# A graph-attention layer on one core: start-up orders set anew, TensorE fed in its gaps, first blocks on other banks, the first column tile closed over two blocks

### Which function is being tuned?

```python
def gnn(x, adj, W, a):                     # x: 4096x128, adj: 4096x4096 of 0/1
    h = x @ W
    s1, s2 = h @ a[:128, 0], h @ a[128:, 0]
    e = leaky_relu(s1[:, None] + s2[None, :], 0.2)
    p = softmax(where(adj > 0, e, -9e15), axis=1)
    return elu(p @ h)

h = maximum(layernorm(x), 0)
out = x + gnn(h, adj, W, a)
```

### What does the change do?

It touches orders, places and counts; the results are the same. On VectorE the factor split `split(1)` goes from behind `aggregate(3)` to behind `aggregate(4)`, both `c_copy` go behind `low`, and the read-back of group 6 goes away (ScalarE now reads all eight groups). On ScalarE the `deviations` come earlier, the last four read-backs come behind `g_high(1)`, and `sanitise(0, 2)` behind all of them and the second `factors`. The minimum is taken of three groups instead of four, turned behind the product of group 4 instead of group 5. TensorE gets 30 instead of 24 start-up transposes, and three stretches of 6, 14 and 10 matmuls of constants around the first groups. The first four blocks are summed on banks 0, 1, 6, 7 first, which h does not use, and on 2, 3, 4, 5 later. The first column tile closes over its last two blocks (`LAST0`) instead of four.

```diff
     GB0 = 4
+    LOW_AT = 4
     LAST = 4
-    WARM = 24
+    LAST0 = 2
+    WARM = 30
+    WARM_TURN = (6, 14, 10)
...
-        H_DVE = (6,)
-        RUN_GROUPS = G // 2
+        RUN_GROUPS = 3
+        EARLY_BANKS, LATE_BANKS = (0, 1, 6, 7), ((2, 3), (4, 5))
...
+            def keep_warm(n):
+                for _ in range(n):
+                    nc.tensor.matmul(ps[:, 6, 0:P], tiny[:, :], tiny[:, :], start=True, stop=True)
...
+            keep_warm(WARM_TURN[0])
             turn(0)
+            keep_warm(WARM_TURN[1])
...
                 if g >= 2:
-                    wait_h(pe, g - 1)
+                    pe.wait_ge(h_act, g - 1)
+                if g == LOW_AT + 2:
+                    pe.wait_ge(bias_ready, 1)
...
+                if g == 1:
+                    keep_warm(WARM_TURN[2])
...
-                if g == 5:
+                if g == LOW_AT:
                     pe.wait_ge(low_ready, 1)
...
-                    for jb in range(T - LAST, T):
+                    for jb in range(T - (LAST0 if first else LAST), T):
...
-            wait_h(pe, G - 1)
+            pe.wait_ge(yT_ready, G)
             for jb in range(GB):
-                products(0, True, jb, range(0, HB))
+                products(0, True, jb, EARLY_BANKS)
+            pe.wait_ge(h_act, G)
...
             for jb in range(GB, GB0):
-                products(0, True, jb, range(0, HB))
-            wait_h(pe, G)
+                products(0, True, jb, EARLY_BANKS)
             for jb in range(GB0):
-                products(0, True, jb, range(HB, HB + 2))
+                products(0, True, jb, LATE_BANKS[0])
...
             for jb in range(GB0):
-                products(0, True, jb, range(HB + 2, ST))
+                products(0, True, jb, LATE_BANKS[1], True)
...
             deviations(0)
-            act.wait_ge(w_in, 32)
-            nc.scalar.activation(square[:, :], wT_sb[:, :], ACT.Square, accum_out=norm2[:, :]).then_inc(norm_ready, 1)
             deviations(1)
             rectify(0)
             deviations(2)
             rectify(1)
+            act.wait_ge(w_in, 32)
+            nc.scalar.activation(square[:, :], wT_sb[:, :], ACT.Square, accum_out=norm2[:, :]).then_inc(norm_ready, 1)
             read_h(0)
+            deviations(3)
             read_h(1)
             act.wait_ge(h_act, 2)
             factors(slice(0, ST))
             rectify(2)
-            deviations(3)
+            deviations(4)
             rectify(3)
             read_h(2)
-            deviations(4)
+            deviations(5)
+            rectify(4)
             sanitise(0, 0, True)
-            rectify(4)
-            deviations(5)
+            rectify(5)
             read_h(3)
-            rectify(5)
+            rectify(6)
             sanitise(0, 1, True)
-            read_h(4)
-            rectify(6)
-            read_h(5)
+            rectify(7)
             act.wait_ge(bias_ready, 1)
...
-            rectify(7)
             g_high(0)
             g_high(1)
+            read_h(4)
+            read_h(5)
+            read_h(6)
+            read_h(7)
+            act.wait_ge(h_act, G)
+            factors(slice(ST, T))
             sanitise(0, 2, True)
-            read_h(7)
-            factors(slice(ST, T))
...
             aggregate(3)
-            split(1, slice(0, ST))
             moments(6)
             shifts(3)
             normalise(4)
             aggregate(4)
+            split(1, slice(0, ST))
             moments(7)
...
             normalise(6)
-            c_copy(0)
             shifts(5)
             normalise(G - 1)
...
             nc.vector.tensor_reduce(low[:, :], hs[:, 0:RUN_GROUPS * GT, NS2], AX.X, ALU.min).then_inc(low_ready, 1)
+            c_copy(0)
             c_copy(1)
...
             weights(0, 0, True)
-            read_h(6)
+            weights(0, 1, True)
             g_low(0)
-            weights(0, 1, True)
             g_low(1)
```

More of the change, by code:

```diff
@@ L180, in gat_kernel @@
         h_act = sem("h_act")
-        h_dve = sem("h_dve")
         ysum_ready = sem("ysum_ready")
@@ L242, in gat_kernel @@
         DVE_TILES = [1, 1, 1, 1, 1, 1, 1, 3]
-        H_DVE = (6,)
-        H_ACT = tuple(g for g in range(G) if g not in H_DVE)
-        RUN_GROUPS = G // 2
+        RUN_GROUPS = 3
+        EARLY_BANKS, LATE_BANKS = (0, 1, 6, 7), ((2, 3), (4, 5))
         block = ctx.enter_context(nc.Block())
@@ L254, in h_tiles @@
         def h_tiles(g):
[L256 to L264, removed]
+            v = ps[:, 2 + 2 * (g % 2):4 + 2 * (g % 2), 0:2 * HC].rearrange("p b (k c) -> p b k c", k=2)
+            return hs[:, g * GT:(g + 1) * GT, 0:HC].rearrange("p (b k) c -> p b k c", k=2), v
         def chosen(eng):
@@ L385, in _ @@
             nc.tensor.matmul(ps[:, 7, 0:2], wT_sb[:, :], a_sb[:, :], start=True, stop=True).then_inc(wa_mm, 1)
+            pe.wait_ge(consts_ready, 1)
+            keep_warm(WARM_TURN[0])
             turn(0)
+            keep_warm(WARM_TURN[1])
             pe.wait_ge(ww_ready, 1)
@@ L395, in _ @@
                 if g >= 2:
-                    wait_h(pe, g - 1)
+                    pe.wait_ge(h_act, g - 1)
+                if g == LOW_AT + 2:
+                    pe.wait_ge(bias_ready, 1)
                 for k in range(GT):
-                    last = nc.tensor.matmul(ps[:, 2 + 2 * (g % 2) + k // 2, (k % 2) * 256:(k % 2) * 256 + HC],
+                    last = nc.tensor.matmul(ps[:, 2 + 2 * (g % 2) + k // 2, (k % 2) * HC:(k % 2 + 1) * HC],
                                             yT[:, g % 2, k * P:(k + 1) * P], ww[:, :], start=True, stop=True)
                 last.then_inc(h_mm, 1)
+                if g == 1:
+                    keep_warm(WARM_TURN[2])
                 if g == 2:
@@ L405, in _, with products @@
                     c_wide(1)
-                if g == 5:
+                if g == LOW_AT:
                     pe.wait_ge(low_ready, 1)
-                    pe.wait_ge(c_copied, 1)
-                    nc.tensor.transpose(ps[:, 6, 0:P], low[:, :].to_broadcast([P, P]), ident[:, :]).then_inc(low_turned, 1)
-            def products(s, first, jb, banks):
+                    nc.tensor.transpose(ps[:, 3 + 2 * (LOW_AT % 2), 512 - P:512], low[:, :].to_broadcast([P, P]),
+                                        ident[:, :]).then_inc(low_turned, 1)
+            def products(s, first, jb, banks, ends=False):
                 if banks[0] == 0:
@@ L435, in products @@
                     last.then_inc(acc_done, 1)
-                elif banks[-1] == ST - 1:
+                elif ends:
                     last.then_inc(w_used, 1)
@@ L441, in quarters @@
                 for quarter in range(4):
-                    for jb in range(T - LAST, T):
-                        products(s, first, jb, range(quarter * QB, (quarter + 1) * QB))
+                    for jb in range(T - (LAST0 if first else LAST), T):
+                        products(s, first, jb, range(quarter * QB, (quarter + 1) * QB), quarter == 3)
             pe.wait_ge(c_copied, 2)
-            pe.wait_ge(consts_ready, 1)
-            wait_h(pe, G - 1)
+            pe.wait_ge(yT_ready, G)
             for jb in range(GB):
-                products(0, True, jb, range(0, HB))
+                products(0, True, jb, EARLY_BANKS)
+            pe.wait_ge(h_act, G)
             pe.wait_ge(ysum_ready, 1)
-            pe.wait_ge(bias_ready, 1)
-            nc.tensor.matmul(ps[:, 6, 0:F], square[:, :], ww[:, H0:H1], start=True, stop=True).then_inc(mean_mm, 1)
+            nc.tensor.matmul(ps[:, 4, 0:F], square[:, :], ww[:, H0:H1], start=True, stop=True).then_inc(mean_mm, 1)
             pe.wait_ge(cq_ready, 2)
-            nc.tensor.transpose(ps[0:T - ST, 7, 0:P], cqp[:, ST:T, 0], ident[:, :]).then_inc(rows_turned, 1)
+            nc.tensor.transpose(ps[0:T - ST, 5, 0:P], cqp[:, ST:T, 0], ident[:, :]).then_inc(rows_turned, 1)
             for jb in range(GB, GB0):
-                products(0, True, jb, range(0, HB))
-            wait_h(pe, G)
+                products(0, True, jb, EARLY_BANKS)
             for jb in range(GB0):
-                products(0, True, jb, range(HB, HB + 2))
+                products(0, True, jb, LATE_BANKS[0])
             pe.wait_ge(mean_ready, 1)
@@ L463, in _ @@
             for jb in range(GB0):
-                products(0, True, jb, range(HB + 2, ST))
-            for jb in range(GB0, T - LAST, GB):
+                products(0, True, jb, LATE_BANKS[1], True)
+            for jb in range(GB0, T - LAST0, GB):
                 for half in range(2):
                     for k in range(GB):
-                        products(0, True, jb + k, range(half * HB, (half + 1) * HB))
+                        products(0, True, jb + k, range(half * HB, (half + 1) * HB), half == 1)
             quarters(0, True)
@@ L476, in _ @@
                         for k in range(GB):
-                            products(s, False, jb + k, range(half * HB, (half + 1) * HB))
```

(21 more changed lines are left out.)

### Where does the old version spend its time?

How to read it: one execution, slowest core, us unless ns; L and a number is a source line. 1 busy time by engine, 2 the same in 40 slices (tenths; PEclk the granted TensorE clock), 3 DMA queues, 4 the chain that set the end, 5 groups by cost and what they waited for, 6 DMA issues and landing times.

```text
span 219.3 us, 6188 instructions
## 1 busy us (share of the span) xinstructions
PE 204.2 (93%) x2215; PEld 178.4 (81%) x2215; DVE 199.6 (91%) x301; ACT 169.5 (77%) x275; POOL 24.4 (11%) x44
## 2 busy tenths in 40 slices
PE   6599969999999899999999999999999999999990
PEld 6488759888886789999877899998868999989680
DVE  2939899999999989999999699999996999999974
ACT  2349999999998199999881699998834999985042
POOL 1447011000000000004100000013000000050023
PEclk9859999999999999999999999999999999999997
DMA  6999999999999999999999999999999998011002
GB/s 161 372 418 422 415 419 421 422 418 417 421 416 418 415 412 391 385 345 392 383 419 418 368 332 395 343 360 401 406 412 420 291 413 321 0 51 45 0 1 100
DMA packets 20497, 73.25 MB, mean 334 GB/s; under 512 B 2420, under 2 KB 2688, under 8 KB 20352
## 3 DMA queue, kind: packets, MB, share of 16 engines
q1 hardware_dynamic: 19440, 69.74, 81.7%
q0 software_dynamic: 608, 3.16, 3.5%
q10 hardware_dynamic: 432, 0.13, 0.2%
HBM read 70.91 MB, written 2.11 MB: 333 GB/s over the span
## 4 chain that ended last, share of the span: by engine, by line
ACT 40%; PE 28%; issue 15%; DVE 11%; DMA 2%; POOL 1%; ACTq 0%; SPq 0%; DVEq 0%
ACT mask L561 25%; PE ps L430 15%; PE ps L433 9%; DVE w L819 7%; ACT gs L546 5%; ACT en L634 3%; ACT acc L636 3%; DMA xs<-in_x 2%; PE ps L398 2%; PE ps L432 2%; ACT hs L536 1%; ACT w L529 1%; PE ps L369 1%; POOL w L323 1%; DVE res L904 1%
## 5 line engine op out<-in xcount | busy, mean ns | idle before, releaser
L430 PE MATMUL ps<-gs,w 128*128 128x258 f16 x1024 | 176.5, 273 | 4.2 <-DVE gs L826 2.6
L433 PE MATMUL ps<-gs,w 128*128 128x129 f16 x1024 | 173.8, 220 | 0.0
L819 DVE SCALAR_TENSOR_TENSOR w<-cp,cqp,mask 128x1024 f32<-128x1024 bf16 (+1 forms) x124 | 158.0, 1327 | 1.0 <-ACT mask L561 0.6
L561 ACT ACTIVATE mask<-ring 128x1024 bf16<-128x1024 int32 x124 | 124.2, 1049 | 4.3 <-DVE w L819 2.4
L430 PEld LDWEIGHTS ps<-gs,w 128*128 128x128 f16 x1024 | 99.9, 98 | 21.0 <-DVE gs L826 6.2
L433 PEld LDWEIGHTS ps<-gs,w 128*128 128x128 f16 x1024 | 99.9, 98 | 2.1
L336 POOL TENSOR_TENSOR res<-en,xs 128x1024 f32<-128x1024 f32 x3 | 7.1, 2364 | 149.5 <-DVEq L879 149.5
L621 ACT COPY acc<-ps 128x516 f32<-128x516 f32 x6 | 3.5, 590 | 19.2 <-PE ps L433 19.2
L546 ACT ACTIVATE gs<-hs,vf 128x129 f16<-128x129 f32 x32 | 12.3, 392 | 0.0
L398 PE MATMUL ps<-ww,w 128*128 128x130 f32 x64 | 10.5, 317 | 1.0 <-ACT w L529 0.9
L323 POOL TENSOR_SCALAR w<-xs,rstd,shift 128x128 f32<-128x128 f32 x22 | 10.1, 472 | 10.3 <-DVE shift L716 9.1
(11 more groups left out here) (78 smaller groups left out, 76.4 us busy)
## 6 DMA issues: line engine op xcount, KB each, us to landing
ring<-in_adjT SPq DMA_DIRECT2D x128, 512.0 KB, 10.3
xs<-in_x SPq DMA_DIRECT2D x3, 512.0 KB, 6.4
cp<-c_scratch POOLq DMA_DIRECT2D x1, 1536.0 KB, 10.3
out<-res POOLq DMA_DIRECT2D x3, 512.0 KB, 7.6
xs<-in_x SPq DMA_DIRECT2D x2, 256.0 KB, 3.6
out<-res SPq DMA_DIRECT2D x2, 256.0 KB, 2.0
wT_sb<-in_wT ACTq DMA_DIRECT2D x1, 64.0 KB, 4.3
ww<-in_W ACTq DMA_DIRECT2D x1, 64.0 KB, 5.6
```

Source lines behind the costliest of these rows:

```text
L430: nc.tensor.matmul(ps[:, i, 0:2 * D], hi, gs[:, jb, :], start=(jb == 0), stop=False)
L433: last = nc.tensor.matmul(ps[:, i, 0:D], lo, gs[:, jb, 0:D], start=False, stop=(jb == T - 1))
L561: nc.scalar.activation(mask[:, jb % MR, :], ring[:, jb % R, :], ACT.Relu, scale=LIFT).then_inc(mask_ready, 1)
L819: nc.vector.scalar_tensor_tensor(w[:, jb % WR, :], cp[:, bass.ds(s * SC, SC)], cqp[:, jb, 1:2], mask[:, jb % MR, :], ALU.max, ALU.min).the ...
```

### How fast was the old version?

| what | value |
|---|---|
| time, median of 3 runs | 220.57 us (219.85 to 220.65) |
| the profiled execution's own time | 221.06 us |
| its span in the profile | 219.3 us |
| TensorE (PE) busy | 204.2 us, 93% |
| VectorE (DVE) busy | 199.6 us, 91% |
| ScalarE (ACT) busy | 169.5 us, 77% |
| GpSimd (POOL) busy | 24.4 us, 11% |
| mean granted TensorE clock | 0.979 |

### Did it help?

New time over old: 1.0042, so close to no change.

The changed kernel takes 221.92 us (median of 20 runs, 220.78 to 223.03), the kernel before in the same comparison 220.88 us (20 runs, 219.85 to 221.44). The ratio is 1.0042, 95% interval 1.0021 to 1.0062: about 1 us slower. The profiled execution of the changed kernel took 221.04 us (span 219.4 us). One thing has to be known to read this profile: the times of the changed kernel lie in two groups, 8 from 220.78 to 221.04 us and 12 from 221.52 to 223.03 us, and the profile is of the first group, while the profiled execution of before (221.06 us) lies among the 11 of its kernel's 20 runs that took 220.83 to 221.44 us.

A forecast was written before the change was run, and what follows sets the result against it. The prediction took VectorE to set the pace from about 26 us, with ScalarE the full engine in the start-up; 220.57 + 0.4 (start-up) - 0.95 (first tile boundary) = 220.0 us, range 218.2 to 222.0.

The forecast's parts named there:

- From about 26 us VectorE sets the pace: VectorE has next to no idle time between tile boundaries, so the end moves with its row's start and its boundary idle time.
- The first weight block comes 2 us earlier: Start-up, VectorE: the minimum, and with it the first weight block, expected about 2 us earlier.
- the third does not move up with it: Start-up, VectorE: third weight block, at 28.20 us before, put 0.4 us later, its mask being behind ScalarE's added work.
- ScalarE's added work and waits: Start-up, ScalarE: one more read-back, groups 6 and 7 read right behind their products; 0.6 us work, some 1.5 us waits.
- the half clock is gone: Start-up, TensorE: clock of 0.62 in 7 to 16 us taken away; one group's eight matmuls took 1.94 instead of 1.06 us.
- the sum's start-up term: Start-up: the third weight block comes 0.4 us later, added to the time as +0.4 us.
- the 1 to 1.8 us of the estimate: Start-up: ScalarE starts 1 to 1.8 us earlier, set against 0.6 us of added work and some 1.5 us of waits.
- The profile of before as the base of the sum: The sum of terms started from 220.57 us for the kernel before.
- the strongest way to the other side: Start-up: added matmuls delay first turns, clock stays low, read-backs hold third block 2.5 us longer, half the boundary won: 222.6 us.
- The closing over two blocks wins all of VectorE's 0.95 us of idle time: First tile boundary: TensorE has half as much to sum after the last weights; VectorE's 0.95 us idle counted as all won.

### Why was the prediction wrong?

Predicted were 220.0 us with a range of 218.2 to 222.0, which is 0.55 us below the 220.57 us from which the sum started: 0.4 us lost in the start-up, 0.95 us won at the first tile boundary. The kernel became slower by 1.04 us, 220.88 to 221.92. The measured time lies within the range, the direction was missed.

**The main cause: the new start-up orders start VectorE's row of weight blocks later, by more than the shorter closing of the first tile and the filled gaps win.** With the old orders and the rest of the change that stands alone (first tile closed over two blocks, the gaps of the first 16 us filled with matmuls of constants) the kernel took 219.21 us, ratio 0.9941 to the kernel before; with the new orders the ratio is 1.0042. So the orders cost 1.0042 / 0.9941 = 1.0102, about 2.2 us, and by the two intervals hardly less than 1.6; the spans of the two profiles differ by 2.1 us (219.4 and 217.3). In this the new orders are taken with what came with them, the minimum of three groups, the last read-back moved to ScalarE and the first blocks on other banks, which no run takes apart. That the start-up sets the end is seen by subtracting, in each profile, the start of block 4's weights from the span:

| kernel | weights of block 4 start, us | span, us | rest, us |
|---|---|---|---|
| before | 31.55 | 219.3 | 187.75 |
| change, closing over four blocks | 33.56 | 221.3 | 187.74 |
| change | 32.24 | 219.4 | 187.16 |
| change, more filling | 32.00 | 219.1 | 187.10 |
| change, mask of block 2 earlier | 32.42 | 219.5 | 187.08 |
| change, more filling and earlier mask | 31.07 | 218.2 | 187.13 |
| old orders, closing over two | 30.44 | 217.6 | 187.16 |
| old orders, closing over two, early filling | 30.16 | 217.3 | 187.14 |

Block 4 is the fifth weight block of VectorE, counted from 0. The rest is 187.7 us with the closing over four blocks and 187.1 us with two, whatever the orders. All else is the start of that block.

Point by point:

- *From about 26 us VectorE sets the pace, and the end moves with the start of its row of blocks.* Right from the fifth weight block on, as the table shows. In the changed kernel VectorE idles until then: from 21 to 30 us it is busy 5.41 of 9 us.
- *The first weight block comes 2 us earlier, the third does not move up with it but comes 0.4 us later, for ScalarE's added work and waits eat its earlier start; the half clock is gone.* This is the step that failed: the sum's start-up term, put at +0.4 us, was about +1.6. The mechanism, ScalarE's list holding the third block, was right. In the two profiles the first block came 2.93 us earlier and the third 0.39 us later (28.59 against 28.20), but that match was partly luck: ScalarE waited 0.78 us for the last products instead of 1.5, and began its work behind the minimum 0.98 us earlier (23.30 against 24.28), just under the 1 to 1.8 us of the estimate. Two things were put at nothing. Between the third and the fifth block VectorE lost another 0.30 us, 0.20 of it waiting for the mask of block 3, so that the fifth, from which its row runs without gaps, came 0.69 us later. And the half clock was only taken away, while in most runs, as is inferred below under the early filling, it comes back in the chain to the third block. The changed kernel's median run has a span of about 220.3 us; less the 187.16 us of its row in the table this puts its block 4, as an estimate, at 33.1 us, 0.9 later than in its profile and 1.6 later than in that of before.
- *The profile of before as the base of the sum.* It had itself lost time to the clock (0.62 from 7 to 16 us, 221.06 us). Of 70 runs of the kernel before 43 took 219.31 to 220.65 us and 27 took 220.79 to 221.44; in the 50 of them that ran beside the experiments, the slower ones have a mean clock of 0.977 to 0.980, like the profiled one (0.979). So the loss is there in a part of the runs only, and the old orders need no filling to be without it: with nothing but the first tile closed over two blocks, the profile has a clock of 1.00 from 7 to 16 us. At full clock the old orders start block 4 at 30.16 to 30.44 us, and the new ones 1.6 to 2.1 us later (32.00 to 32.24). The gain of the early clock had been counted for the changed kernel alone. The profiled time stood above the 219.85 to 220.65 us of the runs of before, which said so.
- *The early filling may fail to hold the clock* (the strongest way to the other side, 222.6 us). It held it: 1.00 from 7 to 16 us. But the orders make new gaps, from 21 to 30 us, which nothing fills, and there the half clock comes back at a place that varies. In the profile of the change it came at 31 us, when the products of the last two groups (6 and 7) were done (0.72 in 30 to 36 us), and cost nothing that the table shows. Where it comes earlier, these products take 3.46 instead of 2.02 us in the middle of the chain, and block 4 starts 1.3 us later; this is from the profile of the changed kernel with the first tile closed over four blocks again, whose start-up is the same. With 60 more matmuls of constants in the new gaps none of 12 runs was above 220.90 us, while 12 of 20 of the change were at 221.52 or more. No profile of the change itself is of such a run; that these 12 are the ones with the clock falling on the products is inferred from these two kernels. So the way to the other side was named by its parts, a low clock and read-backs that hold the third block, but put in the wrong stretch.
- *The closing over two blocks wins all of VectorE's 0.95 us of idle time.* The idle time went (5.05 to 5.89 of 6 us busy), but 0.6 us arrived at the end (187.7 to 187.1 in the table). This term was too large by about 0.35 us. Counted from the start of block 4, TensorE's first product of the second tile starts as before, for it waits for the read-out of the first half of the banks, which VectorE makes behind its third block of the second tile either way (0.72 us of wait, in the profile of the change as in that of the old orders with this closing). At the second boundary VectorE, now ahead, waits 0.20 us that it did not wait before.

The 2.2 us of the orders, by the ratios, each known to about 0.2%: filling the new gaps took 0.22% off (1.0042 to 1.0020), the mask of block 2 ahead of the last two read-backs another 0.39% (to 0.9981), together 1.3 us. The last 0.40% (0.9 us) to the old orders is not taken apart by a run; the profiles show ScalarE's second factors at 27.07 us with both of these against 25.87 us with the old orders, where one read-back instead of four stands between the first `g_high` and these factors.

### What carries over to other kernels?

When a stage is led by one engine's list, ask not when its first item starts but when the item starts from which it runs without gaps; here the first block moved up by 2.9 us and the fifth moved back by 0.7. Before a trace is used as the base of a sum, set its own time among the runs of its kernel: a loss that only some of the runs have (here 27 of 70) can be won back in those runs alone. When gaps of TensorE are filled against the half clock, look for the gaps that the new order opens: here the fall moved from 7 to 16 us to a place behind 24 us, where it can hit the chain.

### What did the runs show of the hardware?

In the profile of the changed kernel TensorE's granted clock fell to half (1.2 of 2.4 GHz; 0.72 as the mean of 30 to 36 us) after stretches in which the engine was busy 2.90 of 5 us, then 2.44 of 4 us, with no single wait over 2.00 us. In a profile of the same start-up, closed over four blocks, it had fallen some 6 us earlier, on the products of groups 6 and 7 (0.71 as the mean of 26 to 30 us). The Trainium skill, TensorE: Matmul & The Clock Gate, section "Why this matters for your kernels", advises against idle gaps above a certain length between bursts of matmuls, to avoid such drops. The runs agree in part: 60 matmuls of constants in the gaps held the clock at 1.00 from 21 to 50 us; but the 2.00 us here are shorter than the gaps that the page warns of, and the clock fell all the same.

The mean clock alone does not tell the time: with the mask of block 2 earlier, runs at 0.985 took 219.60 and 221.02 us. By the profiles it matters where the half clock falls: on the products in the chain it put block 4 1.3 us later, while behind them, at 31 us, it left the rest of the span as it is at full clock (187.16 against 187.10 to 187.16 us).
